# Clearing the tap tiles and the spectral input on VectorE, storing the first taps when they are made, and projecting the last spectral image half by half over two PSUM banks

### What does this kernel compute?

```python
x = x + _L0_conv_ref(_gn(x), ...)   # depthwise 31x31 and 5x5 convolutions, each with batch norm
x = x + _L1_conv_ref(_gn(x), ...)   # the spectral block
x = x + _L2_conv_ref(_gn(x), ...)   # selective scan
x = x + _L3_conv_ref(_gn(x), ...)   # modulated depthwise 7x7 convolution

def _L1_conv_ref(x, fft_filter, w_in, w_dw, w_out):
    t = jnp.einsum('bchw,oc->bohw', x, w_in)                  # 192 -> 192
    tf = jnp.fft.rfft2(patches_8x8(t)) * fft_filter           # per 8x8 patch
    t = unpatch(jnp.fft.irfft2(tf, s=(8, 8)))
    t = depthwise_conv_3x3(t, w_dw)
    x1, x2 = t[:, :96], t[:, 96:]
    g = jax.nn.gelu(x1, approximate=False) * x2
    return jnp.einsum('bchw,oc->bohw', g, w_out)              # 96 -> 192
```

### What was edited?

In `prepare_kernels` GpSimd clears `pad_l3` alone, VectorE clears `pad_l0` before it starts on the maxima, and the taps of each convolution are stored when that convolution's are made. In `spectral_block` VectorE clears `xn`. For the last image GpSimd makes the products of the upper half of the pixels (part 0) first, that half is put through GELU and gated after ten products, its six chunks are projected first, and the projections alternate between the banks `O` and `T[1]`; the statistics of a chunk follow the next chunk's residual.

```diff
@@ prepare_kernels
         def _(pool):
-            for name, t, *_ in plan:
-                nc.gpsimd.memset(pad[name][:], 0.0).then_inc(cleared, 1)
+            nc.gpsimd.memset(pad["l3"][:], 0.0).then_inc(cleared, 1)
...
-            dve.wait_ge(cleared, len(plan))
+            chain.step(dve, v.memset(pad["l0"][:], 0.0))
             dve.wait_ge(abs_done, len(loads))
             for name, t, *src in plan:
+                if name == "l3":
+                    dve.wait_ge(cleared, 1)
...
+                made[name] = chain.n
...
-            sp.wait_ge(chain.sem, chain.n)
             for name, t, *_ in plan:
+                sp.wait_ge(chain.sem, made[name])
                 sp.dma_start(mid[f"taps_{name}"]..., pad[name][:]...).then_inc(stored, 16)
                 sp.dma_start(mid[f"max_{name}"]..., mxr[name][:]).then_inc(stored, 16)
@@ spectral_block
+    POOL_END = POOL[8:] + POOL[:8]
+    GELU_END, GATE_END = 10, 10
+    TAIL = [(o, ch) for part in ((0, 1, 2), (3, 4, 5, 6)) for o in range(NHALF) for ch in part]
...
-            def store(g):
+            def store(g, tail=False):
                 for o in range(NHALF):
-                    sp.wait_ge(added, 2 * NCH * g + (o + 1) * NCH + 2)
+                    sp.wait_ge(added, 2 * NCH * g + (TAIL.index((o, NCH - 1)) + 1 if tail else (o + 1) * NCH) + 2)
...
             nc.gpsimd.memset(ypad[:], 0.0).then_inc(zeroed, 1)
-            nc.gpsimd.memset(xn[:], 0.0).then_inc(zeroed, 1)
...
             def stage(g, p, done, left):            # GpSimd
-                for q, (part, t) in enumerate(POOL):
+                for q, (part, t) in enumerate(POOL if left else POOL_END):
+                    if q == GATE_END and not left:
+                        gate(g, p, 0, True)
...
-            for part in range(PARTS):
-                gate(B - 1, 1, part)
+            gate(B - 1, 1, 1, True)
...
+            def project_last(g, p, k):              # TensorE
+                o, ch = TAIL[k]
+                if (o, ch) in ((0, 0), (0, 3)):
+                    pe.wait_ge(gated, PARTS * g + (2 if ch else 1))
+                pe.wait_ge(added, 2 * NCH * g + max(k + 1, 2))
+                bank = [O, T[1]][k % 2]
+                mm(bank[0:HC, 0:CW], w_out[:, o * HC:(o + 1) * HC], acc[:, p, 0, ch * CW:(ch + 1) * CW], start=True, stop=True).then_inc(o_done, 1)
...
-            act.wait_ge(zeroed, 2)                  # ScalarE
+            act.wait_ge(xn_zeroed, 1)
...
                     if s in POOL_AT:
-                        product(g, p, POOL_AT.index(s))
+                        product(g, p, POOL_AT.index(s), POOL if left else POOL_END)
+                    if s == GELU_END and not left:
+                        gelu(g, p, 0)
...
             for a in range(PA):
                 normalise(0, a, False)
+            act.wait_ge(zeroed, 1)
...
-            for part in range(PARTS):
-                gelu(B - 1, 1, part)
+            gelu(B - 1, 1, 1)
...
+            v.memset(xn[:], 0.0).then_inc(xn_zeroed, 1)   # VectorE, first of the block
...
             for k in range(2 * NCH):
-                residual(B - 1, k)
-                statistics(B - 1, k)
+                residual(B - 1, k, True)
+                if k:
+                    statistics(B - 1, k - 1, True)
+            statistics(B - 1, 2 * NCH - 1, True)
```

More of the change, by code:

```diff
@@ L194, in prepare_kernels @@
         cleared = sem("pads_cleared")
-        chain = Chain(sem("kernels_chain"), 24)
+        chain, made = Chain(sem("kernels_chain"), 25), {}
         stored = sem("kernels_stored")
@@ L817, in spectral_block @@
         A = [bank("psum_a0"), bank("psum_a1")]
-        consts, zeroed = sem("consts"), sem("zeroed")
+        consts, zeroed, xn_zeroed = sem("consts"), sem("zeroed"), sem("xn_zeroed")
         gain_ps, gain_done = sem("gain_psum"), sem("gain")
@@ L917, in _ @@
             store_mv(B - 2, 0)
-            store(B - 1)
+            store(B - 1, True)
             store_mv(B - 1, 1)
@@ L930, in _, with gate @@
             nc.gpsimd.memset(ypad[:], 0.0).then_inc(zeroed, 1)
-            nc.gpsimd.memset(xn[:], 0.0).then_inc(zeroed, 1)
             pool.sem_inc(taps_pool, 2)
-            def gate(g, p, part):
+            def gate(g, p, part, tail=False):
                 pool.wait_ge(gelu_done, PARTS * g + part + 1)
-                pool.wait_ge(taps_pool, NP * (g + 1) + 2 if part == 0 else NP * (g + 1) - NP // 2 + 2)
+                pool.wait_ge(taps_pool, NP * (g + 1) + 2 if part == tail else NP * (g + 1) - NP // 2 + 2)
                 x = slice(part * PX // PARTS, (part + 1) * PX // PARTS)
@@ L1014, in _ @@
             for k in range(2 * NCH):
-                project(B - 1, 1, k)
+                project_last(B - 1, 1, k)
             pe.wait_ge(mv_moved, 16 * B + 48)
@@ L1062, in first_tap, with product @@
                 a_(acc_part(p, h, part), seen(h, p, part, 0), ACT.Copy, scale=w_dw[:, h, 0:1]).then_inc(tap0, 1)
-            def product(g, p, q):
-                part, t = POOL[q]
+            def product(g, p, q, order):
+                part, t = order[q]
                 act.wait_ge(taps_pool, NP * g + q + 1)
@@ L1081, in stage @@
                     if s in TAP0:
-                        first_tap(g, p, 1, PARTS - 1 - TAP0.index(s))
+                        first_tap(g, p, 1, PARTS - 1 - TAP0.index(s) if left else TAP0.index(s))
                     if s in GELU and done:
@@ L1126, in tap, with residual @@
                     v.scalar_tensor_tensor(to, unit(0, p, u, t), w_dw[:, 0, t:t + 1], y, ALU.mult, ALU.add).then_inc(taps, 1)
-            def residual(g, k):
-                o, ch = divmod(k, NCH)
+            def residual(g, k, tail=False):
+                o, ch = TAIL[k] if tail else divmod(k, NCH)
                 if ch == 0:
@@ L1133, in residual, with statistics @@
                 x = xres[:, o, ch * CW:(ch + 1) * CW]
-                v.tensor_tensor(x, x, O[0:HC, 0:CW], ALU.add).then_inc(added, 1)
-            def statistics(g, k):
-                o, ch = divmod(k, NCH)
+                bank = T[1] if tail and k % 2 else O
+                v.tensor_tensor(x, x, bank[0:HC, 0:CW], ALU.add).then_inc(added, 1)
+            def statistics(g, k, tail=False):
+                o, ch = TAIL[k] if tail else divmod(k, NCH)
                 dve.wait_ge(added, 2 * NCH * g + k + 3)
```

### What does the profiler show before the change?

The page is one execution under the profiler, slowest core; times in us unless marked ns, Lnnn a source line. Parts: engine busy times, 40 slices in busy tenths (PEclk is TensorE's granted clock), DMA queues, the critical chain, the costliest instruction groups (busy, mean ns, idle before and its releaser), DMA issues. The chain is left out here.

```text
span 9310.7 us, 126662 instructions
## 1 busy us (share of the span) xinstructions
PE 7949.4 (85%) x35705; PEld 4952.9 (53%) x35705; DVE 6761.0 (73%) x8479; ACT 4380.2 (47%) x9386; POOL 5323.8 (57%) x2575
## 2 busy tenths in 40 slices
PE   7999999998777775888888888888888888789888
PEld 4666666665666552444444444444444444466666
DVE  3555555555588885999999999999999999833333
ACT  1222222222677763666665666656666666411111
POOL 0000000000688885888788878888787887655554
PEclk9999999999899986999999999999999999889999
DMA  5666565664333332433433333333333334255554
GB/s 137 149 152 151 145 160 143 146 159 112 86 94 99 96 96 73 90 85 83 94 84 85 92 84 84 92 84 92 86 84 84 93 82 95 74 129 136 132 136 127
DMA packets 698168, 1001.88 MB, mean 108 GB/s; under 512 B 436589, under 2 KB 565189, under 8 KB 674885
## 3 DMA queue, kind: packets, MB, share of 16 engines
q1 hardware_dynamic: 660294, 823.48, 36.4%
q10 hardware_dynamic: 31519, 131.36, 5.3%
q0 software_dynamic: 5632, 38.62, 1.8%
HBM read 819.89 MB, written 209.22 MB: 111 GB/s over the span
## 5 line engine op out<-in xcount | busy, mean ns | idle before, releaser
L1689 POOL TENSOR_TENSOR l_hc<-l_h,l_crep 128x1176 f32<-128x1176 f32 x1024 | 2531.7, 2477 | 846.6 <-DVE l_h L1728 437.4
L1497 PE MATMUL l_psum_y<-l_hc,l_ident 128*128 128x392 f32 x6168 | 2298.0, 518 | 87.4 <-DVE l_y L1739 82.0
L446 PE MATMUL l_psum_conv<-l_hi,l_toep 112*128 112x432 f16 (+8 forms) x7680 | 1999.7, 329 | 4.8 <-issue 3.6
L1497 PEld LDWEIGHTS l_psum_y<-l_hc,l_ident 128*128 128x128 f32 x6168 | 1225.3, 201 | 997.0 <-issue 153.9
L1728 DVE TENSOR_TENSOR_SCAN l_h<-l_decay,l_psum_dub 128x1179 f32<-128x1179 f32 x576 | 1502.7, 2609 | 53.5
L1593 ACT ACTIVATE l_decay<-l_delta,l_aneg 128x392 f32<-128x392 f32 x2313 | 1310.4, 611 | 1.2 <-POOL l_delta L1645 0.5
L446 PE MATMUL l_psum_conv<-l_lo,l_toep 112*128 112x432 f16 (+8 forms) x3840 | 1261.2, 328 | 0.0
L402 POOL DMA_DIRECT2D l_x<-in_x x32 | 16.6, 518 | 1983.2 <-DVEq L661 1929.1
L1712 DVE TENSOR_TENSOR l_psum_dub<-l_du,l_psum_b 128x1179 f32<-128x1179 f32 x768 | 1067.0, 1389 | 86.2 <-ACT l_du L1580 48.1
L951 POOL TENSOR_TENSOR l_acc<-l_acc,l_prod 96x1568 f32<-96x1568 f32 x256 | 900.6, 3520 | 198.1 <-ACT l_prod L1067 184.2
L446 PEld LDWEIGHTS l_psum_conv<-l_hi,l_toep 112*128 112x128 f16 x7680 | 761.2, 99 | 470.5 <-issue 9.9
(11 more groups left out here) (247 smaller groups left out, 13657.9 us busy)
## 6 DMA issues: line engine op xcount, KB each, us to landing
l_toep<-taps_l SPq DMA_DIRECT2D x384, 645.8 KB
l_crep<-bc_seq SPq DMA_DIRECT2D x1028, 196.0 KB, 3.6
l_toep<-copies SPq DMA_DIRECT2D x384, 154.0 KB
l_brep<-bc_seq SPq DMA_DIRECT2D x514, 98.0 KB, 3.2
l_x<-x ACTq DMA_DIRECT2D x33, 1344.0 KB, 14.6
out_dram<-l_out ACTq DMA_DIRECT2D x32, 1260.0 KB, 7.7
l_x<-x SPq DMA_DIRECT2D x132, 294.0 KB, 7.0
x<-l_xo SPq DMA_DIRECT2D x390, 98.0 KB, 2.4
```

Of the source, the lines that this page charges most:

```text
L446: last = mm(CV[j][:, i0 * B:(i0 + n) * B], rows_[:, r * PITCH:r * PITCH + OUT], img[:, p, i0 + d:i0 + d + n, c * B:(c + 1) * B], start=(d ...
L1497: last = mm(Yb[k][:, 0:TS], ident[:], hc[:, n % RING, k, :], start=(n == 0), stop=(n == NST - 1))
L1689: nc.gpsimd.tensor_tensor(hc[:, n % RING], h[:, n % 4, :, 1:TE], crep[:, q % CRING, n % CN, :].unsqueeze(1).to_broadcast([128, ND, TS]), A ...
```

### How long did it take before?

| what | value |
|---|---|
| time, median of 3 runs (range) | 9304.38 us (9300.33 to 9315.34) |
| the profiled execution's own time | 9312.37 us |
| span of that execution in the trace | 9310.7 us |
| mean granted TensorE clock | 0.939 of full speed |
| busy: TensorE, VectorE, GpSimd, ScalarE | 85%, 73%, 57%, 47% of the span |
| `prepare_kernels` | from the start to about 47.1 us |
| `spectral_block` | about 2327.2 to 3600.4 us |
| a VectorE memset of 128x1176 f32 at the start of the scan block | 1.04 us |
| transfer of the first image into `xin` and its scales into `gn` | issued at 2330.75 and 2331.44, some 12.7 us to landing |

### What was predicted before the run?

The prediction took the blocks, run one after the other, to bound the kernel. Gains of 9 (first taps), 0.4 (spectral input) and 18.1 us (last image) sum to 27.5; 9304.4 - 27.5 = 9277 us, range 9268 to 9286.

### Faster or slower?

The edit hardly moved the run time (-0.24%).

The kernel after takes 9273.45 us (median of 8 runs, 9266.35 to 9285.33) against 9295.94 us (8 runs, 9283.38 to 9315.34) for the kernel before: 22.5 us less, a ratio of 0.9976 with a 95% interval of 0.9965 to 0.9987. The profiled execution took 9268.19 us, with a span of 9266.5 us at a mean granted clock of 0.941.

The account below looks back on a forecast made before the run.

Parts of the forecast that it names:

- Last image: End of `spectral_block`: the aggregate starts near 3568.6 us, not 3586.7; gain 18.1 us, with stores and norm shifting along.
- GpSimd ends at the same point: Last image in `spectral_block`: GpSimd does the same 16 products and two gates, so it still ends at 3553.6 us.
- the six early projections: Last image: the upper half's six chunks are projected, added and measured before GpSimd ends; their residual lands by about 3547 us.
- eight projections at TensorE's 1.7 us: Last image, remaining projections: over two banks TensorE sets the pace, about 1.7 us each instead of 2.58, 13.6 us together.
- First taps: `prepare_kernels`: earlier maxima gain 4.3 or 8.2 us, the earlier store another 2.6; range 6.9 to 10.8, taken as 9 us.
- The early store: `prepare_kernels`: the first taps, ready at 27.7 us, no longer wait until 30.3, so their store starts 2.6 us earlier.
- The spectral input: Start of `spectral_block`: ScalarE no longer waits for GpSimd's clearing until 2344.5 us, only for the transfer at about 2344.1; gain 0.4.
- what a block's end gains, the kernel gains: Whole kernel: blocks run one after the other, so the gains of 9, 0.4 and 18.1 us add to 27.5.
- strongest counter-case: Long convolutions: granted clock, 0.939 on average, falls half a per cent, costing 40 us; about 9317 us; no separate chance given.

### Why the prediction came out as it did

The forecast was 9277 us, 27.5 us less; 9273.45 was measured, 22.5 us less. That the total came so close is in part luck. The gain was 5 us smaller than forecast, and the time still lies below the forecast because the kernel before took 9295.94 us in the same comparison, 8.4 us less than the 9304.4 from which the forecast starts. And in the gain two misses pull against each other: the edited blocks became shorter by more than the sum, 32.4 us in the trace, and the time fell by less than that.

**The main cause.** The last image's projections no longer hand one PSUM bank to and fro between TensorE and VectorE. In the trace before, 14 projections followed one another at 2.51 to 2.58 us each from GpSimd's first gate on; the aggregate of the statistics, which ends the image, started 33.1 us after the last gate, in the new kernel 12.1 us after it. With two banks but the old order of the halves it was 14.9 us, with the new order but one bank 24.4 us. So the second bank brings 18.2 of the 21.1 us by itself and still 12.3 where the halves are in, the halves 8.7 by themselves and 2.9 on top. The statistics' new place, behind the next chunk's residual, was in both of these kernels, and what it adds isn't shown. With the new handling of the last image alone the kernel took 9282.97 us against 9304.99.

**Last image, 18.1 us forecast, 21.1 found.** Right were that GpSimd ends at the same point (1226.3 and 1226.4 us into the block), and that the six early projections fit in before the last gate (the last of them is added at 3539.6 to 3540.2 us, the gate ends at 3543.3). They fit because of the second bank: with one bank the sixth ran past the gate. Mis-sized was the term "eight projections at TensorE's 1.7 us", 13.6 us, and that TensorE sets the pace held for the first of them only. These came every 1.49 us; after four without a gap TensorE's granted clock rose from 0.50 to 1.00, and the last ones came every 1.05 us, which is VectorE's residual and statistics back to back. The prediction took the pace from rows in which TensorE paused after each projection, and so took the low clock as given. The Trainium skill, "TensorE: Matmul & The Clock Gate", section "Part 1: The HAM clock gate", says that the array gets 1.2 GHz while idle and 2.4 GHz once it has been busy; the trace agrees, with 0.52 in the first 5.7 us behind the gate and 1.00 in the next 4.2.

**First taps, 9 us forecast, 10.5 found.** The prediction left open whether VectorE clears float16 zeros one or two at a time (6.9 or 10.8 us) and took a middle. It was two: the 12672 elements went as 6336 uint32 in 5.34 us, and the maxima started at 8.92 instead of 16.78 us. The Trainium skill, "VectorE: DVE Perf Modes", section "Zero memsets can be issued as uint32 (trn2)", says that a zero memset over elements of one or two bytes can be issued at four bytes an element; the trace agrees, with half as many uint32 words as float16 elements, at 0.84 ns a word. The 7168 float32 elements of `xn` took 6.03 us, 0.84 ns each too. The early store was forecast at 2.6 us; with both stores put back behind all taps the next block started at 39.23 instead of 36.63 us. The change to `prepare_kernels` alone made the kernel 9 us faster by the medians, 12 by the ratio.

**The spectral input, 0.4 us forecast, 0.5 found at ScalarE's first write.** GpSimd's clearing of `xn` had hidden the transfer of the first image, which lands only half a microsecond earlier. After the change the transfer is named as the releaser. That the half microsecond reaches the block's end isn't shown: GpSimd's last gate ends 1224.9 to 1226.4 us into the block in the five traces in which VectorE clears `xn`, and 1225.2 to 1228.3 in the four in which GpSimd does.

**The step that is not borne out: "what a block's end gains, the kernel gains".** The edited blocks are 32.4 us shorter in the trace, and the whole change was 22.5 us (12 to 33 by the interval) and, in a second comparison, 21.4 us (12 to 30) faster. The two large parts alone brought 9.0 and 22.0 us, about what their blocks gained. Whether 10 us are lost when both are in, and to what, stays open: leaving `xn` with GpSimd (25.3 us faster) did not clearly bring them back, and no one block is longer in every trace of the kernels with both. What the traces do show is that blocks nobody edited vary by as much: the scan and modulation took 4539.7 us in one execution of the new kernel and 4552.0 in another, at a granted clock of 0.94 and 0.93. Over whole executions of the new kernel it is the same: 9266.35 us at a mean clock of 0.942, 9285.33 at 0.937. The forecast's strongest counter-case, that the granted clock of the long blocks takes a gain back, thus names something that moves the time by this much. As the cause of these 10 us it is only argued, as the mean clock was 0.939 for both kernels in the second comparison. The 0.939 that the forecast gives to the long convolutions is the mean of the whole span: in the trace before the first convolution ran at 0.99, scan and modulation at 0.94 and the last convolution at 0.92.

### What carries over to other kernels?

At the end of a pipeline look for the loop in which two engines pass one buffer to and fro: here a second PSUM bank was worth 18 us over 14 projections, the reordering of the work 3 us on top of it. A pace read from rows in which TensorE pauses holds only while it pauses; without the pauses the clock itself was twice as high within four projections. And a gain of 0.3% that is exact in the trace of its block still has to be looked for in the times, where the other blocks moved by some 10 us from one execution to the next.

### What did the runs show of the hardware?

A zero memset of float16 on VectorE was carried out on uint32 words (96x6336 in 5.34 us), while the same call on GpSimd stayed at float16 (96x6144 in 5.21 us): 0.42 and 0.85 ns a float16 element. VectorE's clearing of `xn` ran beside GpSimd's of `ypad`, 6.03 and 11.31 us, and GpSimd's took 11.31 us in the kernel before too, where VectorE cleared nothing beside it.

The granted clock fell back within a pause of 4 us. Four of the six early projections ran without a gap, and the clock rose at their end (0.50 to 3538.3 us, 0.91 from there to 3539.4). Then TensorE stood idle until 3543.36. In the windows view the early projections and the pause are:

```profile
3533.50:3539.40 5.90, 5.59 (x8) 1.95 (x8) 4.40 (x9) 3.31 (x3) 5.82 (x2) 0.58 0.14 36
3539.40:3543.30 3.90, 0.00 (x0) 0.00 (x0) 1.36 (x3) 0.00 (x0) 3.76 (x2) 0.82 0.01 4
```

In shorter stretches the clock is 1.00 up to 3541.5 us, 0.61 from there to 3543.3, and 0.50 for the first rounds behind the gate. With the old order and two banks there was no such pause, and the 11.6 us behind the first three projections ran at 0.96. The fall took some 1.7 us from what the halves could add to the second bank, 2.9 us as it is. That is an estimate: the first projection took 1.81 us where the last ones took 0.99, and two rounds took 1.49 us where the last ones took 1.05.
